# Graph network on one core: the equal-target matrices of the attention stage, stored in DRAM or compared again from the target rows

**Profile.** The page is one execution under the profiler, slowest core; times in us unless marked ns, Lnnn a source line. Parts: engine busy times, 40 slices in busy tenths (PEclk is TensorE's granted clock), DMA queues, the critical chain, the costliest instruction groups (busy, mean ns, idle before and its releaser), DMA issues. The chain is left out here.

```text
span 1949.2 us, 28536 instructions
## 1 busy us (share of the span) xinstructions
PE 1704.2 (87%) x7231; PEld 1203.9 (62%) x7231; DVE 1579.8 (81%) x3603; ACT 853.0 (44%) x2066; POOL 879.3 (45%) x850
## 2 busy tenths in 40 slices
PE   2676775699999589999999999999579999999994
PEld 1232321577777378888888888888346666666663
DVE  5788874588888778888888888888589999999992
ACT  2334431344444222222222222222148888888885
POOL 3346342333333034343434343433246777767653
PEclk9778677799999889999999999999779999999997
DMA  7999885566565345555555655564377788878761
GB/s 238 323 324 323 298 275 187 178 208 205 207 205 205 136 151 205 212 203 214 200 215 199 215 199 215 199 215 169 132 247 243 262 271 265 271 268 273 264 210 48
DMA packets 218135, 432.65 MB, mean 222 GB/s; under 512 B 27983, under 2 KB 67414, under 8 KB 218069
## 3 DMA queue, kind: packets, MB, share of 16 engines
q1 hardware_dynamic: 167204, 262.83, 38.9%
q0 software_dynamic: 50864, 169.12, 25.6%
HBM read 257.91 MB, written 181.68 MB: 226 GB/s over the span
## 5 line engine op out<-in xcount | busy, mean ns | idle before, releaser
L1292 ACT ACTIVATE qkv_x<-qkv_z,qkv_nmr,qkv_rstd 128x512 f32<-128x512 f32 (+1 forms) x79 | 64.4, 816 | 432.3 <-DVE qkv_nmr L1355 432.3
L852 PE MATMUL bank<-gather_xg,gather_same 128*128 128x512 f32 x198 | 145.7, 832 | 99.1 <-DVE gather_same L583 97.7
L487 POOL DMA_INDIRECT gather_xg<-in_x,kept_edge_index x99 | 134.2, 1356 | 158.9 <-PE bank L852 133.5
L1012 POOL DMA_INDIRECT node_ag<-agg_dram,convolve_node_index x79 | 101.8, 1289 | 193.3 <-ACT node_mean_row L1026 175.9
L1234 POOL TENSOR_TENSOR qkv_rstd<-qkv_veps,qkv_minus_half 128x1 f32<-128x1 f32 (+1 forms) x79 | 43.4, 550 | 317.9 <-DVE qkv_veps L1350 317.9
L1500 POOL DMA_INDIRECT out_dram<-attend_res,kept_edge_index x99 | 112.1, 1132 | 103.4 <-DMA out_dram<-attend_res,kept_edge_index 51.0
L801 ACT ACTIVATE gather_agg<-bank 128x512 f32<-128x512 f32 x99 | 59.0, 596 | 199.0 <-PE bank L852 115.1
L852 PEld LDWEIGHTS bank<-gather_xg,gather_same 128*128 128x128 f32 x198 | 38.4, 242 | 153.1 <-DVE gather_same L583 120.9
L1482 POOL DMA_INDIRECT attend_kve<-kv_dram,kept_edge_index x99 | 102.1, 1031 | 51.6 <-PE bank L1621 24.1
L1478 POOL DMA_INDIRECT attend_qx<-qx_dram,kept_edge_index x99 | 102.2, 1033 | 39.4 <-issue 31.2
L257 PE MATMUL bank<-kept_w_o_hi,attend_hi 128*128 128x512 f32 x396 | 116.4, 416 | 0.0
(11 more groups left out here) (280 smaller groups left out, 4821.3 us busy)
## 6 DMA issues: line engine op xcount, KB each, us to landing
kv_dram<-qkv_kvo SPq DMA_DIRECT2D x78, 512.0 KB
agg_dram<-gather_agg SPq DMA_DIRECT2D x99, 256.0 KB, 5.1
gather_xs<-in_x SPq DMA_DIRECT2D x78, 256.0 KB, 5.0
node_xt<-in_x SPq DMA_DIRECT2D x78, 256.0 KB
y_dram<-node_y SPq DMA_DIRECT2D x78, 256.0 KB, 2.0
qkv_yb<-y_dram SPq DMA_DIRECT2D x78, 256.0 KB
qkv_xc<-in_x SPq DMA_DIRECT2D x78, 256.0 KB, 3.4
qx_dram<-qkv_xb SPq DMA_DIRECT2D x78, 256.0 KB, 2.0
```

The costliest lines, as they stand in the source:

```text
L487: pool.indirect_dma_start(out=xg[s.slot][:, :], out_offset=None, in_=x, in_offset=bass.IndirectOffsetOnAxis(ap=edge_index[:, s.n, 0:1], ax ...
L852: pe.matmul(at(sums, s)[:, :], same[s.slot][:, :], xg[s.slot][:, :], start=True, stop=True).then_inc(summed, 1)
L1012: pool.indirect_dma_start(out=ag[s.slot][:, :], out_offset=None, in_=agg_dram, in_offset=bass.IndirectOffsetOnAxis(ap=node_index[:, s.n:s. ...
```

**Starting point.**

| stretch, us | what runs | PE busy | DVE busy | POOL busy | DMA share |
|---|---|---|---|---|---|
| 40 to 320 | gather stage | 197.20 | 221.66 | 124.83 | 0.91 |
| 1430 to 1925 | attention stage | 477.60 | 460.80 | 328.42 | 0.74 |

**Computes.**

```python
msg = xn[edge_index[0]]                                        # first layer
agg = jax.ops.segment_sum(msg, edge_index[1], num_segments=N)
agg = agg / jnp.maximum(deg, 1.0)[:, None]
...
a = jnp.einsum('ehc,ehc->eh', q[tgt], k[src]) * scale          # second layer
a_max = jax.ops.segment_max(a, tgt, num_segments=M)
ex = jnp.exp(a - a_max[tgt])
denom = jax.ops.segment_sum(ex, tgt, num_segments=M)
attn = ex / denom[tgt]
o_msg = attn[..., None] * v[src]
o = jax.ops.segment_sum(o_msg, tgt, num_segments=M).reshape(M, C)
return o @ Wo.T + bo
```

**Patch.**

`same` is no longer stored in the gather stage, and its DRAM tensor goes. The column of targets is kept in SBUF until the attention stage. There the synchronizing engine loads each chunk's target row spread over 128 partitions, and GpSimd compares it with the column, three chunks ahead of its use.

```diff
--- before.py
+++ after.py
@@ -176,7 +176,6 @@
     y_dram = nc.dram_tensor("y_dram", [NODES, D], F32, kind="Internal").ap()
     qx_dram = nc.dram_tensor("qx_dram", [NODES, 2 * D], F32, kind="Internal").ap()
     apart_dram = nc.dram_tensor("apart_dram", [CHUNKS, P + 1], F32, kind="Internal").ap()
-    same_dram = nc.dram_tensor("same_dram", [CHUNKS * P, P], F32, kind="Internal").ap()
     HALF = P // 2
     kv_dram = nc.dram_tensor("kv_dram", [NODES, 2 * D], F32, kind="Internal").ap()
     dst_f = nc.dram_tensor("dst_f", [1, PADDED], F32, kind="Internal").ap()
@@ -221,6 +220,7 @@
         bias_conv = sb("bias_conv", [P, D])
         favor_out = sb("favor_out", [32, D])
         edge_index = sb("edge_index", [P, CHUNKS, 4], I32)
+        dst_col = sb("dst_col", [P, CHUNKS])
 
         early = ExitStack()
         sb = tensors(early, "early")
@@ -279,7 +279,7 @@
             win = [sb(f"win{i}", [CHUNKS, P]) for i in range(3)]
             folded_win = [sb(f"folded_win{i}", [CHUNKS, P]) for i in range(3)]
             apart = sb("apart", [CHUNKS, P + 1])
-            cols = [sb(f"cols{i}", [P, CHUNKS]) for i in range(3)]
+            cols = [dst_col] + [sb(f"cols{i}", [P, CHUNKS]) for i in range(1, 3)]
             not_last = sb("not_last", [P, CHUNKS])
             below = [sb(f"below{i}", [P, CHUNKS]) for i in range(2)]
             last_f = sb("last_f", [P, CHUNKS])
@@ -309,7 +309,7 @@
             agg = [sb(f"agg{i}", [P, D]) for i in range(3)]
             in_place = [sb(f"in_place{i}", [P, P], BF16) for i in range(3)]
             in_tile = [sb(f"in_tile{i}", [P, 3, TILES], BF16) for i in range(3)]
-            gathered, same_stored, window_loaded = sems("gathered", RING), sems("same_stored", RING), sems("window_loaded", 3)
+            gathered, window_loaded = sems("gathered", RING), sems("window_loaded", 3)
             agg_stored = sems("agg_stored", 3)
             rows_cleared, same_ready, digits_ready, summed, counted, agg_ready, degree_step = (
                 sem(n) for n in ("rows_cleared", "same_ready", "digits_ready", "summed", "counted", "agg_ready", "degree_step"))
@@ -396,10 +396,6 @@
                         wait_before(sp, same_ready, s, 3)
                         sp.dma_start(at(window, s)[:, :], window_on_all(s)).then_inc(at(window_loaded, s), 16)
 
-                    def store_same(s):
-                        sp.wait_ge(same_ready, s.n + 1)
-                        sp.dma_start(same_dram[bass.ds(s.n * P, P), :], same[s.slot][:, :]).then_inc(same_stored[s.slot], 16)
-
                     def store_agg(s):
                         sp.wait_ge(agg_ready, s.n + 1)
                         sp.dma_start(agg_dram[s.n * P:(s.n + 1) * P, :], at(agg, s)[:, :]).then_inc(at(agg_stored, s), 16)
@@ -454,12 +450,11 @@
                     for n in range(CHUNKS + LAG):
                         if n in between:
                             between[n]()
-                        staged(CHUNKS, chunk(n), ((load_window, 3), (store_same, -1), (store_agg, -1)))
+                        staged(CHUNKS, chunk(n), ((load_window, 3), (store_agg, -1)))
                         if n + X_RING < TILES:
                             load_tile(n + X_RING)
                     sp.wait_ge(consts, 48)
                     sp.wait_ge(apart_stored, 16)
-                    wait_all(sp, same_stored, CHUNKS, RING)
                     wait_all(sp, agg_stored, CHUNKS, RING)
                     sp.sem_inc(stores_done, 1)
                     sp.dma_start(part, bass.AP(tensor=agg_dram.tensor, offset=HALF * D, ap=[[P * D, CHUNKS], [1, D]])).then_inc(part_loaded, 16)
@@ -579,7 +574,6 @@
                     def compare(s):
                         wait_landed(dve, window_loaded, s)
                         wait_before(dve, summed, s, RING)
-                        wait_landed_before(dve, same_stored, s)
                         dve.tensor_scalar(same[s.slot][:, :], at(window, s)[:, :], dcol[:, s.n:s.n + 1], None, ALU.is_equal).then_inc(same_ready, 1)
 
                     def digits(s):
@@ -1405,6 +1399,7 @@
             LAG = 9
             ROOTS = 3
             assert CHUNKS % ROOTS == 0 and DEPTH % ROOTS == 0
+            window = [sb(f"window{i}", [P, P]) for i in range(DEPTH)]
             same = [sb(f"same{i}", [P, P]) for i in range(DEPTH)]
             apart = [sb(f"apart{i}", [HEADS, P + 1]) for i in range(DEPTH)]
             qx = [sb(f"qx{i}", [P, 2 * D]) for i in range(RING)]
@@ -1434,7 +1429,7 @@
             nmr = [sb(f"nmr{i}", [P, 1]) for i in range(DEPTH)]
             res = [sb(f"res{i}", [P, D]) for i in range(3)]
             minus_half = sb("minus_half", [P, ROOTS])
-            same_loaded, apart_loaded = sems("same_loaded", DEPTH), sems("apart_loaded", DEPTH)
+            window_loaded, apart_loaded, same_ready = sems("window_loaded", DEPTH), sems("apart_loaded", DEPTH), sem("same_ready")
             qx_got, kv_got, scattered = sems("qx_got", RING), sems("kv_got", DEPTH), sems("scattered", DEPTH)
             turned, hi_ready, lo_ready, made = (sem(n) for n in ("turned", "hi_ready", "lo_ready", "made"))
             z_ready, nmean_ready, squared, veps_ready, rstd_ready, nmr_ready, res_ready = (
@@ -1463,11 +1458,11 @@
                         wait_before(sp, peak_ready, s, DEPTH)
                         sp.dma_start(at(apart, s)[:, :], apart_dram[bass.ds(s.n, 1), :].to_broadcast([HEADS, P + 1])).then_inc(at(apart_loaded, s), 16)
 
-                    def load_same(s):
-                        wait_before(sp, summed, s, DEPTH)
-                        sp.dma_start(at(same, s)[:, :], same_dram[bass.ds(s.n * P, P), :]).then_inc(at(same_loaded, s), 16)
-
-                    steps(sp, CHUNKS + 3, RING, lambda s: staged(CHUNKS, s, ((load, 0), (load_same, -3))), peel_last=3, peel_rings=3)
+                    def load_window(s):
+                        wait_before(sp, same_ready, s, DEPTH)
+                        sp.dma_start(at(window, s)[:, :], window_on_all(s)).then_inc(at(window_loaded, s), 16)
+
+                    steps(sp, CHUNKS + 3, RING, lambda s: staged(CHUNKS, s, ((load, 0), (load_window, -1))), peel_last=3, peel_rings=3)
 
                 @block.gpsimd
                 def _(pool):
@@ -1483,6 +1478,11 @@
                                                 in_offset=bass.IndirectOffsetOnAxis(ap=edge_index[:, s.n, 0:1], axis=0),
                                                 bounds_check=limit, oob_is_err=False).then_inc(at(kv_got, s), 16)
 
+                    def compare(s):
+                        wait_landed(pool, window_loaded, s)
+                        wait_before(pool, summed, s, DEPTH)
+                        pool.tensor_scalar(at(same, s)[:, :], at(window, s)[:, :], dst_col[:, s.n:s.n + 1], None, ALU.is_equal).then_inc(same_ready, 1)
+
                     def inverse_roots(s):
 
                         if s.slot % ROOTS != ROOTS - 1:
@@ -1509,9 +1509,11 @@
                     pool.memset(minus_half[:, :], -0.5).then_inc(cleared, 1)
                     pool.wait_ge(cleared, DEPTH + 1)
                     pool.wait_ge(rows_cleared, DEPTH + RING)
+                    for n in range(3):
+                        compare(Step(RING, 0, n))
                     for n in range(CHUNKS + LAG):
                         staged(CHUNKS, Step(RING, n // RING, n % RING), (
-                            (gather, AHEAD), (inverse_roots, -5), (scatter, -LAG)))
+                            (gather, AHEAD), (compare, 3), (inverse_roots, -5), (scatter, -LAG)))
                     wait_all(pool, scattered, CHUNKS, RING)
 
                 @block.vector
@@ -1615,7 +1617,7 @@
                     def total(s):
                         u = s.slot
                         wait_before(pe, o_ready, s, 2)
-                        wait_landed(pe, same_loaded, s)
+                        pe.wait_ge(same_ready, s.n + 1)
                         pe.wait_ge(pv_ready, s.n + 1)
                         pe.matmul(den_ps, at(same, s)[:, :], at(prob, s)[:, :], start=True, stop=True)
                         pe.matmul(at(sums, s)[:, :], at(same, s)[:, :], at(pv_e, s)[:, :], start=True, stop=True).then_inc(summed, 1)
```

**Outcome.** Slower: a run takes 1.6% more time than it did.

The changed kernel takes 1976.55 us (median of four runs, 1972.7 to 1984.07) where the kernel before takes 1946.18 us beside it: 1.0156 times as long, 95% interval [1.0134, 1.0179], or 30 us slower. The traced executions took 1951.01 and 1984.07 us, 33 us apart.

A forecast was written before the change was run, and what follows sets the result against it. The prediction took transfers to bound the gather stage and TensorE and VectorE together to bound attention. It summed 1947 - 15 (stores removed) + 3 (VectorE held up) = 1935 us, range 1922 to 1950 us.

The forecast's parts named there:

- The 15 us that the gather stage was to give back: Gather stage: dropping the stores, which occupy 19 us of all DMA engines, saves about 15 us over 99 chunks.
- 3 us for holding VectorE up: Attention stage: the GpSimd comparison may delay VectorE, which idles only 0.34 us a chunk; charged 3 us.
- the comparison as a quarter of GpSimd's 128x512 addition, 0.32 us: Attention stage: a 128x128 comparison takes a quarter of 1296 ns, 32 us over 99 chunks, and fits narrowly on GpSimd.
- a room that the forecast itself put at 77 us: Attention stage: GpSimd time left from 495 us after 328 us busy and another 90 us for issue gaps.
- The way to the other side that the forecast named: Attention: comparison and VectorE block each other 0.32 us every chunk, costing 20 to 30 us; about 1956 us; slower: 0.16.
- the stores' 19 us: Gather stage: 92 stores of 128 rows at 26 ns a packet occupy all 16 DMA engines for 19 us.
- A DMA share of 0.91: Gather stage, 40 to 320 us: DMA engines busy 0.91 of the time, so transfers bound the stage.
- the window loads: Attention stage: each has as many rows and bytes as the load it replaces, so nothing is gained there.

**Why the prediction was wrong.**

The forecast was 1935 us, 12 us faster; the kernel became 30 us slower, 1976.55 against 1946.18 us. The 15 us that the gather stage was to give back came out at 2 to 3 us. The new comparison was charged 3 us for holding VectorE up and nothing for its own time on GpSimd; the attention stage lost 35 us.

**The main cause** is the comparison's time on GpSimd in the attention stage. With it left out, and the window loads issued where the kernel before loads the stored matrices, the kernel took 1944.04 us. Added alone to the kernel before, writing to a tile that nobody reads, it gave 1972.76 us (median), with three of ten runs on a lower level of 1943 to 1950 us. GpSimd runs its instructions in order and issues two gathers and a scatter per chunk beside it. Its work per chunk, busy time and the gaps that nothing else ends, rose from 4.16 to 5.12 us, past the 4.97 us of TensorE and VectorE, and the attention step went from 4.97 to 5.33 us: 35 us over 98 steps.

**The step that failed: the comparison as a quarter of GpSimd's 128x512 addition, 0.32 us, which fits narrowly into GpSimd's idle time and so costs nothing.** The estimate scaled a 128x512 addition of 1296 ns to 128x128 as if time went by size alone. The comparison takes 0.62 us undisturbed and 0.89 us on average, 0.91 between 1460 and 1900 us: 88 us over 99 chunks, against a room that the forecast itself put at 77 us. Undisturbed it would have been 61 us, inside that room, so twice the length and the waiting together overfilled it. The trace of the kernel before showed that time does not go by size alone, as a memset of 128x8 took 104 ns and one of 128x128 204 ns; but it had no comparison on this engine from which 0.62 us could be read, and its one affine select of 128x128 took 288 ns.

**The 3 us charged because the comparison might hold VectorE up** had the right pair of engines and the wrong victim. The comparison reads SBUF and waited for VectorE's operations with two SBUF inputs, 0.28 us a chunk on average; the longest took 1.65 us. VectorE itself lost little: its four most affected operations grew by 34, 11, 6 and 8 ns a chunk, 6 us in all. The way to the other side that the forecast named, both engines blocked for 0.32 us in every chunk and attention 20 to 30 us slower, came near the 35 us measured by luck: it had half the comparison's length and the loss on VectorE. Blocking is the part that tips the balance: a memset of 648 ns a chunk, which is never blocked, cost 3 us in the comparison's place, one of 929 ns 18 us, and the comparison of equal mean 27 us. The last 10 us are left open; the comparison varies between 0.6 and 1.65 us where the memset is even, but that this is the reason was not tried.

**Room on average was taken for room in time.** The forecast added up GpSimd's idle time, but an in-order queue also has deadlines. With the memset of 648 ns moved ahead of the two gathers the kernel took 1973.54 us instead of 1948.01, at the same 4.8 us of work a step, which is less than 4.97: the gathers left later, VectorE waited 21 us for keys and values instead of 4, and GpSimd 29 us for a scatter to land instead of 14. With the comparison moved there it was hardly blocked (641 ns on average) and GpSimd's work fell to 4.96 us a step, and yet the kernel took 1981.49 us. Work past the others' step is therefore one way to the loss and gathers that leave late are another; how the 30 us of the changed kernel divide between them is not shown. With the gather of keys and values put first instead it took 1968.67 us, and VectorE waited for the normalization's results in their place. No order of the three tried brought the time back.

**That a stage so full of transfers gives back 15 of the stores' 19 us** failed too, though it cost less. The last comparison there started 0.4 us earlier and the attention stage 2.1 us; over five traces with the stores and four without, the means differ by 2 and 3 us. What the DMA engines gave up, SyncE, which issues these transfers, spent in waiting for buffers. Its queue's waits (SPq) from 40 to 320 us, before (total us, times, longest):

```profile
SPq L157 <- ACT gather_xsq L809: 59.2, 41, 5.4
SPq L405 <- ACT gather_agg L801: 19.1, 23, 4.3
SPq L397 <- DVE gather_same L583: 18.0, 31, 2.8
```

and after:

```profile
SPq L157 <- ACT gather_xsq L803: 93.4, 54, 8.0
SPq L397 <- DVE gather_same L577: 27.3, 41, 4.5
SPq L401 <- ACT gather_agg L795: 23.6, 22, 4.0
```

The transfers wait for computation to free their buffers, 93 instead of 59 us on the tiles for the squares. All of SyncE's waits there come to 53 us with the store doubled, 107 with one store a chunk and 163 with none; the other traces of the last two kinds give 104 to 111 and 161 to 164. VectorE's busy time stays 222 us. A DMA share of 0.91 looked like a bound and was not: with the store doubled the engines moved 328 GB/s at 0.98, with one store a chunk 304. That doubling cost 10 us by the times (1.0050 [1.0030, 1.0070]), so the stage may be near that bound; the one trace of it, of its fastest run, does not show the 10 us. Some computing does wait for single transfers, with and without the stores: VectorE 39 and 36 us for window loads, ScalarE 83 and 76 us for the sums to be stored. What exactly sets the stage's time is not settled.

**What held:** the window loads cost nothing measurable (1944.04 us with them and without the comparison). GpSimd was not the bound of attention before, as 0.65 us more a chunk cost it 3 us; that TensorE and VectorE were is read from their 478 and 461 busy of 495 us, and no run tried it.

**What to carry to other kernels.**

Before work is given to an engine that seems half idle, add up its whole step: busy time, the gap of each issue and the new operation with its fixed part, and hold it against the step of the slowest engine; here 4.16 us had room for 0.65 us and not for 0.93. Add what it will wait for the other engines, here 0.28 us on top of 0.62. On an engine that issues gathers, place matters as much as length: 0.65 us cost 3 us behind the gathers and 28 us ahead of them. A high DMA share alone does not show a bound. Look at the issuing queue too: where it waits for buffers, as here for 107 of 280 us, fewer bytes may only lengthen that wait.

**What the runs showed of the hardware.**

- GpSimd's 128x128 float32 comparison took 0.62 us undisturbed, where VectorE's took 0.28 us in the gather stage; GpSimd's 128x512 addition took 1.30 us, its memsets of 128x640 and 128x976 0.65 and 0.93 us.
- A comparison that met three successive VectorE operations with two SBUF inputs took 1.63 us, one that met two 1.23 us (medians), and each of these operations grew by at most 34 ns on average. The memset, which only writes, was never stretched beside the same ones. The Trainium skill, "SBUF — State Buffer", section "SBUF: two separate sides", limits the conflict with two SBUF inputs to a GpSimd operation that reads SBUF; the trace agrees, 0.63 to 0.66 us for each of the 99 memsets of 128x640.
- The kernel before with the added comparison has two levels of time, 1943 to 1950 us in three runs and 1971 to 1981 us in seven. What picks the level was not found.
